# Cross-attention with a quantised MLP: x transposed by DMA, the context loaded in two pieces

**Profile.** The page is one execution under the profiler, slowest core; times in us unless marked ns, Lnnn a source line. Parts: engine busy times, 40 slices in busy tenths (PEclk is TensorE's granted clock), DMA queues, the critical chain, the costliest instruction groups (busy, mean ns, idle before and its releaser), DMA issues.

```text
span 946.0 us, 20727 instructions
## 1 busy us (share of the span) xinstructions
PE 876.1 (93%) x7866; PEld 318.9 (34%) x7866; DVE 489.7 (52%) x1670; ACT 804.5 (85%) x876; POOL 188.1 (20%) x223
## 2 busy tenths in 40 slices
PE   6699999999999999999999999999999999999982
PEld 5333333333333333333333333333333333333221
DVE  6153654646455465655546565454656555464335
ACT  1399898989989898898999889889998989999980
POOL 2122222111222211222221122222012222201000
PEclk8699999999999999999999999999999999999995
DMA  7977465567655557755556676545767555575000
GB/s 132 176 124 125 87 96 97 99 90 119 109 89 89 99 89 102 111 92 104 92 103 99 102 115 96 97 90 95 109 102 113 91 103 93 94 108 76 2 16 8
DMA packets 99565, 90.66 MB, mean 96 GB/s; under 512 B 25549, under 2 KB 95838, under 8 KB 99418
## 3 DMA queue, kind: packets, MB, share of 16 engines
q1 hardware_dynamic: 81610, 84.73, 53.5%
q10 hardware_dynamic: 16404, 3.97, 3.9%
q0 software_dynamic: 1440, 0.51, 0.5%
HBM read 60.04 MB, written 25.18 MB: 90 GB/s over the span
## 4 chain that ended last, share of the span: by engine, by line
PE 53%; ACT 24%; DMA 12%; issue 7%; DVE 2%; DVEq 1%; ACTq 0%; POOLq 0%; POOL 0%
ACT probs L540 23%; PE acc L692 22%; PE scores L676 13%; DMA y_t<-ctx_t 11%; PE stage L584 6%; PE stage L593 6%; ACT gate_tanh L545 2%; PE stage L761 1%; PE stage L720 1%; PE stage L609 1%; DMA q_rows<-s_scratch 1%; PE stage L705 1%; PE stage L603 1%; PE stage L841 1%; PE stage L744 0%
## 5 line engine op out<-in xcount | busy, mean ns | idle before, releaser
L540 ACT ACTIVATE probs<-scores 128x1024 f32<-128x1024 f32 (+1 forms) x832 | 784.8, 1044 | 95.0 <-PE scores L676 88.9
L692 PE MATMUL acc<-probs,v_ones 128*18 128x512 f32 (+1 forms) x3328 | 443.0, 601 | 0.6 <-issue 0.3
L676 PE MATMUL scores<-q_rows,k_rows 50*128 50x256 bf16 (+1 forms) x3328 | 266.0, 274 | 25.7 <-ACT probs L540 14.4
L676 PEld LDWEIGHTS scores<-q_rows,k_rows 50*128 50x128 bf16 (+1 forms) x3328 | 124.7, 96 | 406.4 <-ACT probs L540 340.1
L469 POOL TENSOR_TENSOR k_rest<-k,k_parts 128x512 f32<-128x512 f32 (+1 forms) x47 | 52.9, 1126 | 313.4 <-DVEq L998 307.9
L448 POOL TENSOR_TENSOR rstd<-var_eps,minus_half 128x2 f32<-128x2 f32 x32 | 22.8, 712 | 362.2 <-DVE var_eps L949 362.2
L692 PEld LDWEIGHTS acc<-probs,v_ones 128*18 128x18 f32 (+1 forms) x3328 | 58.5, 96 | 96.3 <-issue 49.4
L878 DVE TENSOR_SCALAR_CACHE_REDUCE k<-stage 128x512 f32<-128x512 f32 (+1 forms) x60 | 34.4, 573 | 107.7 <-PE stage L584 107.7
L584 PE MATMUL stage<-y_t,kv_sb 97*128 97x512 f32 (+1 forms) x120 | 58.1, 567 | 15.5 <-DMA y_t<-ctx_t 15.4
L938 DVE COPY v_ones<-stage 128x256 f32<-128x256 f32 (+1 forms) x120 | 39.2, 368 | 50.3 <-PE stage L593 50.1
L593 PE MATMUL stage<-kv_sb,y_t 97*128 97x128 f32 (+1 forms) x390 | 58.6, 289 | 0.0
(11 more groups left out here) (131 smaller groups left out, 566.8 us busy)
## 6 DMA issues: line engine op xcount, KB each, us to landing
k_rows<-k_scratch SPq DMA_DIRECT2D x192, 128.0 KB, 4.8
k_rows<-k_scratch SPq DMA_DIRECT2D x96, 144.2 KB, 7.2
k_scratch<-k_parts SPq DMA_DIRECT2D x32, 384.0 KB, 5.5
y_t<-ctx_t SPq DMA_DIRECT2D x15, 600.4 KB, 7.9
k_scratch<-k_parts SPq DMA_DIRECT2D x16, 432.8 KB, 3.2
q_rows<-q_scratch SPq DMA_DIRECT2D x96, 64.0 KB, 2.3
q_scratch<-q_parts SPq DMA_DIRECT2D x16, 192.0 KB, 3.8
x_in<-x SPq DMA_DIRECT2D x16, 128.0 KB, 7.8
```

What stands on the lines that cost most here:

```text
L540: act.activation(probs[0:n, probs_slot(par, u), :], scores[0:n, SLOTS[par][u], :], ACT.Exp, scale=SCORE_SCALE).then_inc(exped, 1)
L676: last = pe.matmul(scores[0:KEYS[t], SLOTS[par][u], a * BANK + i * SQ:a * BANK + (i + 1) * SQ], k_rows[rows, par, p, t * P:t * P + KEYS[t] ...
L692: last = pe.matmul(acc[32 * c:32 * c + VW, :], v_ones[0:n, par, t, g * STRIPS + c, :], pair, start=(t == 0), stop=(t == TILES - 1))
```

**Timings so far.**

| what | value |
|---|---|
| time, median of 3 runs | 953.52 us (948.62 to 954.66) |
| profiled execution, its own time | 947.86 us |
| its span | 946.0 us |
| granted TensorE clock, mean | 0.974 |
| TensorE busy | 876.1 us (93%) |
| ScalarE busy | 804.5 us (85%) |
| VectorE busy | 489.7 us (52%) |
| GpSimd busy | 188.1 us (20%) |
| chain that ended last | PE 53%, ACT 24%, DMA 12%, issue 7% |
| of it, the context's load | 11% |

**Task.**

```python
def attn(x, y):                     # x: layernormed, (16, 256, 128); y: (16, 1601, 96)
    q = (x @ wq + bq); k = (y @ wk + bk); v = (y @ wv + bv)      # then 16 heads of 8
    attn = softmax(q @ k.T / sqrt(8), axis=-1)
    return (attn @ v) @ wo + bo

def ffn(x):
    gate = silu(bitlinear(x, w_gate))      # bitlinear: round x to 8 bits per row,
    up = bitlinear(x, w_up)                # weights to -1, 0, 1 times a scale
    return bitlinear(gate * up, w_down)

x = x + attn(layernorm(x), ctx_768)
x = x + ffn(layernorm(x))
```

**Patch.** The two transposes of quantised x on TensorE and the copy out of PSUM are replaced by one DMA transpose that ScalarE issues after unit 21; for the last batch, which runs after the loop, they stay. `xq` is no longer a use of `stage` inside the loop. The context is loaded in two transfers, columns 0 to 511 ahead of x and the rest behind it; the first key projection waits for the first, the second for the other. A semaphore `units_ready` tells ScalarE that the scales of x are there. In the first batches the load of batch 1 is issued ahead of one spread of keys.

```diff
--- before.py
+++ after.py
@@ -78,10 +78,11 @@
 
 
 STAGE_AT = {"k0": 1, "down": 3, "k1": 5, "out1": 7, "o": 9, "wo": 11, "k2": 13, "k3": 15, "v0": 17, "x": 19,
-            "q": 21, "xq": 23, "gate0": 25, "up0": 29, "bound": 31, "flag": 33, "v1": 35, "gate1": 37,
-            "v2": 41, "up1": 43, "v3": 45, "out0": 49}
+            "q": 21, "gate0": 25, "up0": 29, "bound": 31, "flag": 33, "v1": 35, "gate1": 37, "v2": 41,
+            "up1": 43, "v3": 45, "out0": 49}
 
 TURN_AT = [38, 50]
+TURN_X_AT = 21
 
 STAGE_ORDER = sorted(STAGE_AT, key=STAGE_AT.get)
 
@@ -240,6 +241,7 @@
         mlp_w_in = sem("mlp_w_in")
         x_loaded = sem("x_loaded")
         y_loaded = sem("y_loaded")
+        y_head_loaded = sem("y_head_loaded")
         y_first = [sem(f"y_first{i}") for i in range(len(SPLITS))]
         k_written = [sem(f"k_written{i}") for i in range(len(SPLITS))]
         k_spread = [sem(f"k_spread{i}") for i in range(len(SPLITS))]
@@ -312,6 +314,8 @@
         o_ready = sem("o_ready")
         o_t_ready = sem("o_t_ready")
         xq_ready = sem("xq_ready")
+        xq_landed = sem("xq_landed")
+        units_ready = sem("units_ready")
         xq_t_ready = sem("xq_t_ready")
         tanh_ready = sem("tanh_ready")
         hq_ready = sem("hq_ready")
@@ -343,8 +347,10 @@
             def load(n):
 
                 sp.wait_ge(v_made, len(V_STEPS) * n)
-                sp.dma_start(y_t[0:DC, :], ctx_t[n]).then_inc(y_loaded, DMA)
+
+                sp.dma_start(y_t[0:DC, 0:BANK], ctx_t[n][:, 0:BANK]).then_inc(y_head_loaded, DMA)
                 sp.dma_start(x_in[:, :, :], x_view[n]).then_inc(x_loaded, DMA)
+                sp.dma_start(y_t[0:DC, BANK:SK], ctx_t[n][:, BANK:SK]).then_inc(y_loaded, DMA)
 
             def load_first(i):
 
@@ -417,8 +423,8 @@
             write_k(0, 1)
             spread_q(0, 0)
             write_k(0, 2)
+            spread_k(0, 0, 1)
             load(1)
-            spread_k(0, 0, 1)
             spread_k(0, 0, 2)
             sp.dma_start(w_raw[:, :, :], mlp_w).then_inc(mlp_w_in, DMA)
             load_pads(1)
@@ -540,7 +546,15 @@
                 act.activation(probs[0:n, probs_slot(par, u), :], scores[0:n, SLOTS[par][u], :], ACT.Exp,
                                scale=SCORE_SCALE).then_inc(exped, 1)
 
+            def turn_x_q(f):
+
+                act.wait_ge(xq_ready, f + 1)
+                act.wait_ge(h_turned, DMA * TH * f)
+                act.dma_start_transpose(xq_t[:, :].rearrange("p (c q) -> p c q", q=P),
+                                        x_q[:, :, :].rearrange("p t e -> p (t e)")).then_inc(xq_landed, DMA)
+
             def tanh_gate(f, t, bank):
+                act.wait_ge(units_ready, f + 1)
                 act.wait_ge(gate_made, TH * f + (t + 1))
                 act.activation(gate_tanh[:, t, :], bank[:, :], ACT.Tanh, scale=gate_half[:, t:t + 1]).then_inc(tanh_ready, 1)
 
@@ -548,11 +562,14 @@
 
                 act.wait_ge(hq_ready, TH * f + (t + 1))
                 act.wait_ge(h_turned, DMA * (TH * f + t))
+                act.wait_ge(xq_landed, DMA * (f + 1))
                 act.dma_start_transpose(hq_t[:, t, :].rearrange("p (c q) -> p c q", q=P), h_q[:, t, :]).then_inc(h_turned, DMA)
 
             def iteration(b, par, mlp, prep):
                 for u in range(UNITS):
                     exp_unit(b, par, u)
+                    if mlp and u == TURN_X_AT:
+                        turn_x_q(b - 1)
                     if mlp and u in TURN_AT:
                         turn_h(b - 1, TURN_AT.index(u))
                     for t in range(TH):
@@ -577,6 +594,8 @@
                 if is_first(n):
                     pe.wait_ge(y_first[min(i, len(SPLITS) - 1)], DMA)
                 elif i == 0:
+                    pe.wait_ge(y_head_loaded, DMA * n)
+                elif i == 1:
                     pe.wait_ge(y_loaded, DMA * n)
                 bank = k_first[i] if is_first(n) else stage
                 if use is not None:
@@ -731,7 +750,10 @@
             def make_gate(f, t, use):
 
                 if t == 0:
-                    pe.wait_ge(xq_t_ready, f + 1)
+                    if isinstance(f, int) and f == B - 1:
+                        pe.wait_ge(xq_t_ready, 1)
+                    else:
+                        pe.wait_ge(xq_landed, DMA * (f + 1))
                 if use is not None:
                     take_stage(use)
                 bank = stage if use is not None else gate_last[t]
@@ -814,8 +836,6 @@
                         turn_o(f, stage_use(b, "o"))
                     if mlp and u == STAGE_AT["wo"]:
                         make_wo(f, stage_use(b, "wo"))
-                    if mlp and u == STAGE_AT["xq"]:
-                        turn_xq(f, stage_use(b, "xq"))
                     if is_first(b) and u == STAGE_AT["gate1"]:
                         total_weights(stage_use(b, "gate1"))
                     for t in range(TH):
@@ -1105,9 +1125,10 @@
                 dve.tensor_scalar(up_unit[:, :], x_unit[:, :], w_mean[:, 1:2], None, ALU.mult)
                 dve.drain()
                 dve.tensor_tensor(h_unit[:, :], gate_half[:, :], up_unit[:, :], ALU.mult)
+                dve.drain().then_inc(units_ready, 1)
 
             def take_xq(f):
-                dve.wait_ge(xq_turned, f + 1)
+                dve.wait_ge(xq_turned, 1)
                 dve.tensor_copy(xq_t[:, :], stage_bf[:, 0:SQ]).then_inc(stage_free, 1)
                 dve.drain().then_inc(xq_t_ready, 1)
 
@@ -1268,14 +1289,9 @@
                     units_of_x()
                 if prep:
                     take_q(n)
+                    reach_of_q(n)
                 else:
                     skip(1)
-                if mlp:
-                    take_xq(f)
-                else:
-                    skip(1)
-                if prep:
-                    reach_of_q(n)
                 if mlp:
                     take_gate(f, 0)
                     take_up(f, 0)
```

**Forecast.** The bound was taken to move within a batch between TensorE and ScalarE's exponentials. The terms summed as 953.5 − 15.4 + 3.8 + 4.5 = 946.4, so 946 us was predicted, 8 in 10 between 933 and 962.

**After the run.** Run time went up by 5.3%.

The kernel with the change takes 1003.1 us (median of 4 runs, 999.83 to 1004.32) against 954.09 us before: 1.0527 times as long, 95% interval 1.0485 to 1.0568. That is 49 us more, outside the predicted range.

A forecast was written before the change was run, and what follows sets the result against it.

The forecast's parts named there:

- The context's wait would vanish: First key projection of the next batch: the wait for the whole context, 15.4 us over 13 batches, goes: −15.4 us.
- the 3.4 us of the prologue: Context load: landing time of a 192 KB piece in the prologue, taken for the piece the first projection needs.
- Taking the two small transposes off TensorE would bring nothing: Transposes of x: TensorE loses two and VectorE a copy, but ScalarE leads about there, so no gain.
- ScalarE's issue would cost 3.8 us: DMA transpose issue on ScalarE's queue: about 0.25 us more in each of 15 batches, +3.8 us.
- The gap of 0.44 us: ScalarE's queue: gap a DMA transpose's issue opened before the next exponential; less 0.22 us of slack.
- The landing: Transposed x: lands 3 to 4.5 us after issue, on average 0.3 us late, times 15: +4.5 us.
- The point by which the data are due: Before the tanh and its 0.39 us product: data may land about 3.6 us after an issue near 452.6 us.
- The strongest case for slower: Transposed x lands behind key rows in flight, 6 us after issue; 2.4 us lost per batch, 36 us, about 978 us.
- slower by over 1%: Whole kernel: outcome slower than before by over 1%, given a chance of 0.16.

**Why the prediction was wrong.**

The main cause: in the change the transposed x lands 7.2 us after its issue (median), because it shares the DMA engines with transfers that SyncE has in flight, and TensorE and ScalarE run dry before it does. TensorE waits 54.7 us for it in 14 batches, and ScalarE stands idle for 41.0 us ahead of the tanh that needs its product, where it had not been idle before. With SyncE's next transfers, the second spread of key rows and what stands behind it, held back until the transpose has landed, and nothing else altered, the landing takes 2.3 us and the kernel 935.6 us in place of 1003.1 us.

- **The context's wait would vanish, −15.4 us: right in the batches.** With the context loaded in two pieces, and x still transposed on TensorE, the kernel took 935.7 us against 954.4 us, 18.7 us less (13.6 to 25.8 us by the interval). Behind the first 100 us TensorE's wait for the context fell from 14.0 to 1.1 us; at the start it rose from 1.5 to 7.3 us, as the first load had moved behind a spread of keys, which the forecast did not count. The first piece landed in 5.9 us there, not in the 3.4 us of the prologue that the forecast took, and that was still early enough: the whole context had taken 7.9 us.
- **Taking the two small transposes off TensorE would bring nothing: as forecast.** With the transpose landing in time, and TensorE free of its own, the kernel takes 935.6 us; with TensorE's transposes kept and the context in two pieces, 935.7 us. TensorE waits longer for exponentials then, 25.2 us against 20.5 us.
- **ScalarE's issue would cost 3.8 us: it cost nothing that shows.** With the transpose issued at the same place into a buffer that nobody reads, the kernel took 937.2 us, 1.5 us above the same kernel without it, and the two kernels' runs overlap. In its trace the tanh starts 6.78 us behind the first exponential of the run ahead of it, just as in the kernel before. The gap of 0.44 us that the forecast took from the transposes of h did not open here. The sum was rounded up besides: 0.44 − 0.22 is 0.22 us a batch, 3.3 us in all.
- **The landing, "for half the bytes I estimate 3 to 4.5 us: on average 0.3 us late", +4.5 us: this step failed.** The landing took 7.2 us, and the term measured 54.7 us of waits. The point by which the data are due, 3.6 us after the issue, came out right: TensorE runs dry 3.59 us after it. Luck had a part in that. The issue comes 2.17 us behind the first exponential of the run of four ahead of it, which would be 451.75 us in the kernel before and not 452.6 us, and the data are due as much earlier, when TensorE reaches the product. But the landing isn't a matter of bytes alone. The estimate scaled the median of the transposes of h, 4.8 us, by the size. In the same trace, that of the kernel before, those landings ran from 2.4 to 9.2 us at one size, so something other than size set them, and TensorE had waited for them only 0.5 us, so their median said nothing of whether a wait would be met. The new transpose stands where six spreads of key rows, 768 KB, have just been issued. The trace of the kernel before had them already; here are their issue and the busy tenths of the DMA engines from 449 to 458 us in 40 slices, with the place of the new issue near 452 us:

```profile
449.49 2.68 SPq L377 DMA_DIRECT2D k_rows<-k_scratch  x6
```

```profile
DMA  0000005588999999999999999999999999998810
```

The Trainium skill (DMA: Bandwidth & Descriptors, section "Issuing engines are not separate DMA queues") says that transfers started by different engines run on the same 16 DMA engines and interleave. The trace agrees: in one batch of the change, with the DMA share at 1.07, the transpose took 7.4 us; in one with the key rows held back, with the share at 0.13, it took 2.3 us. The change itself has such a case: in its last batch, without key rows, the landing took 2.3 us and nobody waited.
- **The strongest case for slower named this very mechanism**, a landing behind the key rows in flight, and all that is slower by over 1% had a chance of 0.16. It put the landing at 6 us and the time at 978 us. With 7.2 us the same sum gives 953.5 − 15.4 + 3.8 + 15 × 3.6 = 996 us.
- **The clock was left out.** In one batch of the change the granted clock was 1.00 before the wait and 0.85 in the 8.5 us behind it, part of them at 1.2 GHz in place of 2.4. Between 100 and 900 us it is 0.96, where the kernel with the split load alone has 1.00. TensorE's value sums and scores take 17.0 and 3.5 us longer than in that kernel (459.4 against 442.4 us, 269.1 against 265.6 us). The Trainium skill (TensorE: Matmul & The Clock Gate, Part 1) has the throttled clock as the default that activity lifts; the trace agrees in 13 of the 14 waits, behind which the granted clock is 0.68 to 0.85 for 8.5 us, and behind one it is 1.00.

The sum of the largest terms against the kernel with the split load alone, by the traces: 54.7 us of waits and 20.5 us of slower matmuls, less 11.3 us that TensorE no longer waits for exponentials (20.5 us fell to 9.2 us), is 63.9 us. The spans differ by 998.0 − 935.6 = 62.4 us, the medians by 67.4 us. The split's gain of 18.7 us then brings the loss against the kernel before down to the 49 us measured.

**What to carry to other kernels.**

Price a new DMA that something waits for by the transfers in flight at its place in the program, not by its bytes alone: look up what the other queues have issued in the microseconds before, and the longest landing of its kind, not the median. Where two loads meet and one of them is not urgent, try to hold that one back: here a single wait on the queue of the key rows took 67 us off. And look whether the engine leads at the place where work is taken off it; the transposes that TensorE was rid of gave nothing even with a landing in time (935.6 us against 935.7 us).

**What the runs showed of the hardware.**

A DMA transpose of 128 by 256 values of two bytes, 64 KB, lands in 2.3 us on nearly idle DMA engines and, in the change, in 5.6 to 8.9 us beside the spreads of key rows. Its issue took 1.19 us on ScalarE's queue and moved no exponential. The key rows' spread keeps the DMA engines fully busy at a rate far below what they move elsewhere: in one stretch of the kernel with the key rows held back (428 to 440 us in 40 slices: busy tenths, GB/s) a write of the keys reached 352 GB/s, and the spread behind it ran mostly between 100 and 210 GB/s with the same share (from 437 us on, the last ten slices, beside a further write of keys):

```profile
DMA  0009500000000299940000008889999999999999
GB/s 0 0 7 275 156 0 0 0 0 0 0 0 0 102 345 352 348 164 0 0 0 0 0 0 116 259 195 208 140 133 109 106 116 188 106 99 109 143 106 120
```

So whether the DMA engines are taken is read from their busy share; the GB/s don't tell.
